# Transposing attention probabilities in two 64-row halves of the TensorE array, right behind the scores

### What does this kernel compute?

```python
# x, ctx: (32, 256, 256); Wq, Wk, Wv: (256, 1024); 16 heads of 64
qh = split_heads(layernorm(x) @ Wq); kh = split_heads(ctx @ Wk); vh = split_heads(ctx @ Wv)
dots = einsum('bhid,bhjd->bhij', qh, kh) * 64 ** -0.5
dots = where(mask | causal, -float32_max, dots)
attn = softmax(dots, axis=-1)
out = einsum('bhij,bhjd->bhid', attn, vh)
x = x + merge_heads(out) @ Wo + bo
x = x + expert_ffn(layernorm(x))      # routed by argmax, second phase
```

### What does the change do?

Each 128x128 transpose becomes two: the source's rows 0 to 63 are turned by the lower 64 rows of the array into bank 0 of `psT`, and rows 64 to 127 by the upper 64 rows into bank 1. The transposes of pair p are issued directly behind the scores of pair p+2, ahead of the values of pair p-1, and the waits of the transposes stand ahead of the scores. `PT` is laid out as eight blocks of 128 columns; blocks 0 and 1 are those of `dead_rows`. The copy to `PT` puts the two halves of each block together, and the values read two blocks at a time, which for the second key tile do not lie side by side.

```diff
--- before.py
+++ after.py
@@ -98,7 +98,7 @@
         KT = sb("KT", [P, PAIRS, N])
         V = sb("V", [P, TT, INNER])
         Sm = sb("Sm", [P, 4, 2, 384])
-        PT = sb("PT", [P, 2, 512])
+        PT = sb("PT", [P, 8, P])
         OTh = sb("OT_hi", [P, PAIRS, N], F32R)
         OTl = sb("OT_lo", [P, PAIRS, N], F32R)
         causal = sb("causal", [P, 384], BF16)
@@ -522,15 +522,21 @@
                                                 KT[rows, p, 0:(it + 1) * P], start=True, stop=True)
                 last.then_inc(s_sc, 1)
 
-            def probs_t(b, p, first=False):
+            def probs_ready(b, p, first=False):
 
                 pe.wait_ge(s_pn, 2 * G(b, p))
                 if not first:
                     pe.wait_ge(s_pt, G(b, p) - 1)
+
+            def probs_t(b, p):
+
                 for side in range(2):
                     for i, src in enumerate((2 * P, 0, P)):
-                        last = nc.tensor.transpose(psT[:, side, i * P:(i + 1) * P], Sm[:, p % 4, side, src:src + P],
-                                                   ident[:])
+                        o = (3 * side + i) * DH
+                        for h in range(2):
+                            rows = slice(DH * h, DH * h + DH)
+                            last = nc.tensor.transpose(psT[:, h, o:o + DH], Sm[rows, p % 4, side, src:src + P],
+                                                       ident[rows, rows])
                 last.then_inc(s_pt_pe, 1)
 
             def values(b, p, first=False):
@@ -542,11 +548,13 @@
                     pe.wait_ge(s_dead, b + 1)
                 if p % 4 == 0:
                     pe.wait_ge(s_v, 4 * b + p // 2 + 2)
-                for t, cols in ((0, slice(256, 512)), (1, slice(0, 256))):
+                for t in range(TT):
                     for side in range(2):
                         h = 2 * p + side
+                        q = 2 + 3 * side
+                        blocks = (slice(q + 1, q + 3), slice(side, q + 1, q - side))[t]
                         last = nc.tensor.matmul(psO[DH * side:DH * side + DH, 0:N], V[:, t, DH * h:DH * h + DH],
-                                                PT[:, side, cols], start=(t == 0), stop=(t == 1))
+                                                PT[:, blocks, :], start=(t == 0), stop=(t == 1))
                 last.then_inc(s_o_pe, 1)
 
             def iteration(b, prev, nxt):
@@ -558,13 +566,14 @@
 
                         pe.wait_ge(s_pf, b)
                     ahead = later(b, p + 2, nxt)
+                    probs_ready(b, p, not prev and p == 0)
                     if ahead:
                         score_pair(*ahead)
+                    probs_t(b, p)
                     if p > 0:
                         values(b, p - 1, not prev and p == 1)
                     elif prev:
                         values(b - 1, STEPS - 1)
-                    probs_t(b, p, not prev and p == 0)
                     if p == WO_AT[1] and prev:
                         wo(1, b - 1)
                     if p == WO_AT[0]:
@@ -664,7 +673,9 @@
                 act.wait_ge(s_pt_pe, G(b, p))
                 if not first:
                     act.wait_ge(s_o_pe, G(b, p) - 1)
-                nc.scalar.activation(PT[:, :, P:512], psT[:, :, 0:384], ACT.Copy).then_inc(s_pt, 1)
+                nc.scalar.activation(PT[:, 2:8, :].rearrange("p b (h c) -> p h b c", h=2),
+                                     psT[:, :, 0:6 * DH].rearrange("p h (b c) -> p h b c", c=DH),
+                                     ACT.Copy).then_inc(s_pt, 1)
 
             def exps(b, p, side):
                 for it, o in ((0, 0), (1, P)):
@@ -894,7 +905,7 @@
 
             def dead_rows(b):
                 for side in range(2):
-                    last = nc.vector.tensor_scalar(PT[:, side, 0:P], iota_j[:, 0:P], firstk[:, 0:1], 1.0 / N,
+                    last = nc.vector.tensor_scalar(PT[:, side, :], iota_j[:, 0:P], firstk[:, 0:1], 1.0 / N,
                                                    ALU.is_lt, ALU.mult)
                 last.then_inc(s_dead, 1)
```

### What does the profiler show before the change?

One profiled execution on the slowest core, in us unless ns is written; L12 is line 12 of the kernel. 1 busy time (PEld: TensorE's weight loads), 2 busy tenths in 40 slices (PEclk: granted clock), 3 DMA queues, 4 the chain that ended last, 5 costly groups with the idle time before them and its releaser, 6 DMA issues. The chain is left out here.

```text
span 1688.8 us, 42231 instructions
## 1 busy us (share of the span) xinstructions
PE 1609.2 (95%) x12580; PEld 1280.1 (76%) x12581; DVE 1250.1 (74%) x5313; ACT 1009.0 (60%) x3110; POOL 284.8 (17%) x377
## 2 busy tenths in 40 slices
PE   5999999999999999999999999999999999994885
PEld 4777777888778877778778778777888787873664
DVE  5667877777777777777787777878777777774663
ACT  3666666566656656656666656666566666652663
POOL 1001111101101111111011011111110111111776
PEclk9999999999999999999999999999999999996998
DMA  7750000000000000000000000000000000002761
GB/s 208 218 149 26 25 21 25 26 26 20 26 19 21 24 25 25 20 26 26 20 25 23 23 20 26 25 26 20 26 26 20 26 19 20 13 14 86 209 182 41
DMA packets 69294, 77.67 MB, mean 46 GB/s; under 512 B 10983, under 2 KB 63373, under 8 KB 69265
## 3 DMA queue, kind: packets, MB, share of 16 engines
q1 hardware_dynamic: 61010, 60.17, 12.9%
q0 software_dynamic: 7680, 16.93, 2.8%
q10 hardware_dynamic: 576, 0.23, 0.0%
HBM read 47.61 MB, written 33.88 MB: 48 GB/s over the span
## 5 line engine op out<-in xcount | busy, mean ns | idle before, releaser
L674 ACT ACTIVATE Sm<-Sm,mneg 128x128 f32<-128x128 f32 (+1 forms) x1024 | 455.8, 449 | 373.1 <-DVE mneg L907 372.3
L907 DVE CUSTOM_DVE_ANT_0 Sm<-psS,MK 128x128 f32<-128x128 f32 (+1 forms) x1024 | 304.5, 354 | 123.2 <-PE psS L521 113.4
L548 PE MATMUL psO<-PT,V 128*64 128x256 f32 x2048 | 277.5, 392 | 2.6 <-ACT PT L667 2.0
L521 PE MATMUL psS<-KT,QT 64*128 64x128 f32 (+1 forms) x2048 | 238.0, 351 | 4.1 <-DVE mneg L907 2.6
L532 PEld LDWEIGHTS psT<-ident,Sm 128*128 128x128 f32 x1536 | 163.7, 141 | 98.7 <-issue 98.1
L532 PE MATMUL psT<-ident,Sm 128*128 128x128 f32 x1536 | 224.6, 282 | 0.0
L548 PEld LDWEIGHTS psO<-PT,V 128*64 128x64 f32 x2048 | 124.3, 136 | 124.1 <-issue 74.6
L667 ACT ACTIVATE PT<-psT 128x768 f32<-128x768 f32 x256 | 205.7, 803 | 6.6 <-PE psT L532 2.5
L674 ACT ACTIVATION_READ_ACCUMULATOR Sm<-Sm,mneg 128x1 f32 x1024 | 195.6, 191 | 0.0
L924 DVE TENSOR_TENSOR Sm<-Sm,rinv 128x512 f32<-128x512 f32 x256 | 192.9, 753 | 0.0
L396 POOL DMA_INDIRECT lists<-stg,lrow x64 | 75.0, 1171 | 623.6 <-DVE lrow L860 613.9
(11 more groups left out here) (155 smaller groups left out, 2961.1 us busy)
## 6 DMA issues: line engine op xcount, KB each, us to landing
lists<-pad SPq DMA_DIRECT2D x8, 1560.0 KB, 16.2
XS<-lists SPq DMA_DIRECT2D x48, 260.0 KB
x_in<-in_x SPq DMA_DIRECT2D x32, 256.0 KB, 2.7
ctx_in<-in_ctx SPq DMA_DIRECT2D x32, 256.0 KB, 2.8
xr<-in_x SPq DMA_DIRECT2D x32, 256.0 KB, 2.7
W2R<-in_L_ffn_weights SPq DMA_DIRECT2D x1, 2048.0 KB
out<-Y,tok POOLq DMA_INDIRECT x96
W2R<-in_L_xattn_Wq SPq DMA_DIRECT2D x1, 1024.0 KB, 9.4
```

The source lines that it names most:

```text
L521: last = nc.tensor.matmul(psS[:, side, o:o + (it + 1) * P], QT[rows, p, it * P:(it + 1) * P], KT[rows, p, 0:(it + 1) * P], start=True, sto ...
L548: last = nc.tensor.matmul(psO[DH * side:DH * side + DH, 0:N], V[:, t, DH * h:DH * h + DH], PT[:, side, cols], start=(t == 0), stop=(t == 1))
L674: nc.scalar.activation(v, v, ACT.Exp, bias=mneg[:, p % 2, k:k + 1], scale=-1.0, accum_out=rsum[:, p % 2, k:k + 1]).then_inc(s_exp, 1)
L907: nc.vector.tensor_tensor_reduce(out=Sm[:, p % 4, side, cols], in0=psS[:, side, cols], in1=MK[:, cols], scale=-SCALE, scalar=3e38, op0=ALU ...
```

### How fast was the old version?

| | |
|---|---|
| median of 3 runs | 1690.18 us (1689.29 to 1690.4) |
| profiled execution: its own time, span | 1690.55 us, 1688.8 us |
| TensorE matmul busy | 1609.2 us, 95% |
| TensorE weight load busy | 1280.1 us, 76% |
| VectorE busy | 1250.1 us, 74% |
| ScalarE busy | 1009.0 us, 60% |
| GpSimd busy | 284.8 us, 17% |
| 400 to 1400 us: TensorE, loads, VectorE, ScalarE busy | 1000.00, 797.02, 776.70, 619.00 us; granted clock 1.00 |
| transposes of the probabilities, line 532 | 1536 matmuls, 224.6 us busy |
| scores, line 521; values, line 548 | 2048 each, 238.0 and 277.5 us busy |
| copy of the transposes to `PT`, line 667 | 256 copies of 803 ns |

### What was expected?

The prediction took TensorE to bound the kernel. Per batch, 6 steps of 0.09 us saved less 0.25 us waited gave 0.29 us; times 32 batches, 9 us: 1681 us, range 1652 to 1700 us.

### Did it help?

New time over old: 0.9831, so faster.

The changed kernel takes 1661.13 us (median of 8 runs, 1658.29 to 1661.8) against 1689.51 us before (8 runs, 1688.44 to 1690.4): a ratio of 0.9831, 95% interval 0.982 to 0.9842. It is 28.4 us faster; the forecast was 9 us. The span of the profiled execution fell from 1688.8 to 1657.7 us.

The account below looks back on a forecast made before the run.

Parts of the forecast that it names:

- TensorE's own sequence: Whole kernel: TensorE is busy without a break from 400 to 1400 us, so only its own sequence counts.
- the price of a pair of half transposes: Transposes block: a pair of half loads takes about 0.106 us, so six pairs take nearly the earlier 0.61 us.
- The logits' row: Logits' matmuls: only 32 moving columns yet 0.106 us each, taken to show that a 128x128 load limits transposes too.
- The rearrangement: Transposes behind scores: three breaks remain; first load hidden under the last score matmul and shorter last one save 0.09 us.
- The wait: Ahead of the scores, once a batch: TensorE waits about 0.3 us for VectorE's normalisation (0.25 in the sum).
- case of a slower kernel: Normalisation ends last in three steps a batch, 0.3 us each, transposes save nothing: 1708 us; chance of slower 0.28.
- the right mechanism in a side sentence: Transposes block: paired half loads might pass in half the time, saving 0.3 us, kernel 1620 us; given little weight.
- Both terms: Each batch: the gain, 6 steps of 0.09 us saved, and the loss, 0.25 us waited.

### Why the prediction had the direction right and the size wrong

**What sets the time.** The prediction said that TensorE's own sequence bounds the kernel. That held: TensorE was busy for all of 400 to 1400 us before and for 980.90 of 1000 us after, and what it lost was a wait.

**The step that failed: the price of a pair of half transposes.** The prediction took 0.106 us for a pair, from the logits' matmuls, which move only 32 columns and still take 0.106 us each (0.85 us for eight); it concluded that the weight load is the limit and that six pairs cost what six full transposes do. Measured, the pairs come 0.062 us apart, the full transposes 0.109 us. For six that is 0.28 us in each of 256 steps. The logits' row was of the wrong kind of load. The loads of the full transposes in the kernel before show it (weight loads in narrow windows, start and length, the second group from the scores of the changed kernel):

```profile
804.09 0.14 PEld L532 LDWEIGHTS psT<-ident,Sm 128*128 128x128 f32 x1 [0.38 <-issue]
804.15 0.25 PEld L532 LDWEIGHTS psT<-ident,Sm 128*128 128x128 f32 x2
```

```profile
808.42 0.19 PEld L521 LDWEIGHTS psS<-KT,QT 64*128 64x128 f32 x2 [0.36 <-issue]
808.53 0.30 PEld L521 LDWEIGHTS psS<-KT,QT 64*128 64x128 f32 x4
```

At the head of the block, where no matmul holds it up yet, the second load of a transpose follows the first after 0.06 us and each is 0.14 us long; the loads of the fp32 scores come in pairs 0.11 us apart and are 0.19 us long. The later loads of the full transposes come 0.11 us apart, with the matmuls. So the full transposes were not held by their loads. That it was the 128 moving columns, and that half the columns nearly halved them, fits these numbers but is argued: the change halves rows and columns together. The Trainium skill, "TensorE: Matmul & The Clock Gate", section "LDWEIGHTS (loading the stationary operand)", gives a load as about its columns divided by 1.2, in ns; for 128 columns that makes an estimate of 107 ns. The logits agree with it (0.106 us on the mean of the eight), the transposes' loads do not (0.06 us), and here the measurement decides.

**The rearrangement was given a value that it did not have.** The prediction said that the break between scores and transposes goes and one behind the values comes, three in each step before and after, and that 0.09 us of a step is saved. The two were named rightly: the loads are idle for 0.02 us ahead of the transposes and for 0.39 us ahead of the projections. The third, between transposes and values, is a change of shape too, but there the loads are idle for only 0.07 us, where before the change they were idle for 0.33 us between scores and values. The Trainium skill, "TensorEngine Tiling (Array Packing)", section "Key Properties", says that a change of tiling mode drains the engine. The trace fits it in that idle loads stand at the changes and hardly any between scores and half transposes; how long they are differs: 0.33 to 0.39 us behind scores and values, 0.07 us behind half transposes, and 0.17 us behind full transposes where these stood between scores and values. Less idle time of the loads was still no gain. Scores, transposes and values now take 2.238 us; with the 0.28 us of the faster pairs put back it would be 2.518, against 2.476 before. By this sum the rearrangement by itself costs 0.04 us, and the pairs are the whole saving. So the direction of the forecast was partly luck: the rearrangement, the only saving that it counted, gave none, and the pairs, which it put at nothing, gave all of it.

**The wait was named rightly and was too small.** The prediction put about 0.3 us of waiting once in a batch (0.25 in its sum), and the rest as one step without a gain. Step 3 of each batch grew from 3.55 to 3.98 us. It was foreseen that the normalisation ends behind the time at which the scores were ready to start (in the trace of before 805.99 against 805.77 us). What was missed is that the scores now start another 0.22 us behind its end, and that the length of this step is then set by VectorE's chain, so the larger saving of the step is lost in it entirely. The prediction's case of a slower kernel had three waits in a batch, and there are three: steps 2 and 7 wait too, for 0.11 and 0.21 us more than before. Together the idle time ahead of the scores grew by 1.04 us a batch; with the projections 0.10 us shorter, 0.94 us of the gain was given back. With the wait put between scores and transposes the kernel took 1633.85 us instead of 1661.13: 0.78 us a batch came back.

**The main cause.** The 28.4 us are the halves run in pairs, and not their place. With the twelve half transposes in the old place, behind the values, the kernel took 1660.69 us; with full transposes in the new place it took 1756.24 us, 67 us more than before. Only with the halves does the place pay, since only they have the scores' shape: a step's scores, transposes and values take 2.387 us with the halves in the old place and 2.238 in the new one. Of those 0.15 us a step, 1.19 us a batch, next to nothing was left in the time, since the wait ahead of the scores took 1.04 us a batch. That the gain needs a lower and an upper half running at the same time was shown too: with the same transposes in the order six lower, six upper, the kernel took 1692.09 us.

**The sum.** Forecast: six steps of 0.09 us less 0.25, 0.29 us a batch, 9 us. Measured: eight times 0.238 us less 0.94, 0.96 us a batch. The prediction had named the right mechanism in a side sentence (pairs in half the time, 0.3 us less for the block, 1620 us) and given it little weight; it came true for the pairs (0.28 us), and the waits and the rearrangement kept the time at 1661 us. Both terms were too small, the gain by 1.36 us a batch and the loss by 0.69.

### What carries over to other kernels?

Price an instruction from rows of its own kind: a transpose and an ordinary fp32 matmul of the same shape load their weights at different rates, and the distance of the first two loads of a block shows the load's rate before matmuls hold it up. When work moves forward, put its wait directly ahead of it and not ahead of the block in front, above all where that block feeds the engine that the wait is for; here this was worth 27 us, as much as the change. Here half-array work paid only when neighbours alternated between the halves, and the new place only when its neighbour had the same tile shape.

### What did the runs show of the hardware that was not expected?

- fp32 transposes load 128 columns of weights 0.06 us apart (128 rows, or 64), ordinary fp32 matmuls 0.11 us apart.
- A 64x64 transpose of one half takes a place of about 0.06 us; one of each half share it. Grouped by half, twelve took nine places, so some still ran together across the boundary.
- A block of six full transposes takes 0.606 us behind the values and ahead of work of its own shape, and 0.806 us between scores and values, both of other shapes.
- The idle time of the loads at a change of tile shape depends on the block ahead of it: 0.33 to 0.39 us behind scores and values, 0.17 us behind full transposes, 0.07 us behind half transposes.
